# A six-stage general path put under one branch, store queue and buffers of the first stage changed, and the last eight expert jobs computed with the hidden rows turned

### What does this kernel compute?

```
xn   = layernorm(x)                                   # (6250, 256)
h    = xn @ W                                         # four heads of 64
p    = exp(leaky_relu(a_src[src] + a_dst[dst]) - max over edges of dst)
gat  = relu(segment_sum(p / sum(p) * h[src], dst) + bias)
mix  = gelu((q @ (k^T v)/N + xn) @ w1 + b1) @ w2 + b2 + xn   # q, k, v from xn @ w_qkv
x1   = x + gat + mix
z    = layernorm(x1) * gamma + beta
best two experts of 8 by z @ Wr + br, their softmax weights w
out  = x1 + sum over the two: w_e * (gelu(z @ W1[e] + fb1[e]) @ W2[e] + fb2[e])   # hidden width 512
```

### What does the change do?

Three things are changed. The stores of turned tiles go out from GpSimd in place of SyncE, from six buffers in place of four; all loads of x are issued ahead of the source indices, and the normalising runs five tiles ahead in place of three. A dense job computes its hidden values already turned (weights stationary, the tile's rows moving), in two banks by turns, with the bias given to ScalarE's Gelu as a column; VectorE's bias addition, TensorE's transposes of the hidden rows and ScalarE's copy of them fall away for these eight jobs, and one load fetches the bias columns as single values. The general path's six stages become functions that one block calls under one branch per engine; between them, inside the branch, the engines meet by a semaphore. Not shown: the other engines' bodies, which are like the two shown, and the stages' own text, which is moved but the same.

```diff
-            xn4 = sb("xn4", [P, 4, D], c=ph)
-            xnT4 = in_W2(4224, 4 * D).rearrange("p (u k n) -> p u k n", u=4, k=KT)
+            xn6 = in_W2(6656, 6 * D).rearrange("p (u n) -> p u n", u=6)
+            xnT6 = sb("xnT6", [P, 6, KT, P], c=ph)
...
-                    def keep_xnT(t):
-                        sp.wait_ge(xnT_ready, t + 1)
-                        sp.dma_start(xnT_dram[t], xnT4[:, t % 4]).then_inc(xnT_out[t % 4], 16)
-
...
-                    load_x(2)
-                    load_x(3)
+                    for c in range(2, CHUNKS):
+                        load_x(c)
...
-                    for c in range(4, CHUNKS):
-                        load_x(c)
-                    for t in range(NT):
-                        keep_xnT(t)
-                        if t % CHUNK == 4 and t > CHUNK:
-                            keep_rows(t // CHUNK - 1)
-                        if t == 3 * CHUNK:
+                    for c in range(CHUNKS):
+                        keep_rows(c)
+                        if c == 2:
                             sp.wait_ge(local_ready, GT)
                             sp.dma_start(local_dram.rearrange("(k p) e -> p k e", p=P), local[:]).then_inc(local_out, 16)
-                    keep_rows(CHUNKS - 1)
                     sp.wait_ge(table_out, 16 * CHUNKS)
-                    for v in range(4):
-                        sp.wait_ge(xnT_out[v], 16 * len(range(v, NT, 4)))
+                    for v in range(6):
+                        sp.wait_ge(xnT_out[v], 16 * len(range(v, NT, 6)))
                     sp.wait_ge(local_out, 16)
 
                 @block.gpsimd
@@ -553,6 +544,9 @@
                     pool.wait_ge(limits_set, 1)
                     for g in bounds:
...
+                    for t in range(NT):
+                        pool.wait_ge(xnT_ready, t + 1)
+                        pool.dma_start(xnT_dram[t], xnT6[:, t % 6]).then_inc(xnT_out[t % 6], 16)
...
-                        if t >= 4:
-                            act.wait_ge(xnT_out[t % 4], 16 * (t // 4))
-                            act.wait_ge(h_done, t - 3)
-                        act.activation(xnT4[:, t % 4], psA[t % 2][:, 0:KT * P].rearrange("p (k n) -> p k n", k=KT), ACT.Copy).then_inc(xnT_ready, 1)
+                        if t >= 6:
+                            act.wait_ge(xnT_out[t % 6], 16 * (t // 6))
+                            act.wait_ge(h_done, t - 5)
+                        act.activation(xnT6[:, t % 6], psA[t % 2][:, 0:KT * P].rearrange("p (k n) -> p k n", k=KT), ACT.Copy).then_inc(xnT_ready, 1)
...
-                        if t % CHUNK == 2 and t // CHUNK + 1 < CHUNKS:
+                        if t % CHUNK == 0 and t // CHUNK + 1 < CHUNKS:
...
-                        if t == CHUNK + 2:
-                            normalised(2)
+                        if CHUNK + 2 <= t < CHUNK + 5:
+                            normalised(t - CHUNK)
                         mean_variance(t)
                     for t in range(NT):
                         if t + 2 * CHUNK < NT:
                             moments(t + 2 * CHUNK)
-                        if t % CHUNK == 3 and t // CHUNK + 1 < CHUNKS:
+                        if t % CHUNK == 1 and t // CHUNK + 1 < CHUNKS:
                             inverse_deviations(t // CHUNK + 1)
-                        if t + 3 < NT:
-                            normalised(t + 3)
+                        if t + 5 < NT:
+                            normalised(t + 5)
                         if t + 2 * CHUNK < NT:
                             mean_variance(t + 2 * CHUNK)
...
+            hidden_cols = cells(5800, NE * HK).rearrange("p (e c) -> p e c", c=HK)
...
+            def hidden_of(a):
+                return hidT if a % 2 == 0 else hid[:].rearrange("p (c n) -> p c n", c=HK)
+
+            def hidden_bank(a):
+                return (ps_up, ps_hT)[a % 2]
...
+                    def hidden_columns():
+                        sp.dma_start(hidden_cols, fb1.rearrange("e (c p) -> p e c", p=P), allow_slow_non_contiguous=True).then_inc(cols_in, 16)
...
+                            dve.wait_ge(bias_in[n % 4], 32 * bias_count[n] - 16 * (a // 4 + 1))
...
-                            if jobs_with(s - 1):
+                            if jobs_with(s - 1) and jobs_with(s - 1)[1] != "dense":
...
+                    def dense_gelu(n, a):
+                        act.wait_ge(up_done, n + 1)
+                        act.wait_ge(cols_in, 16)
+                        if a == 0:
+                            act.wait_ge(down_done, n_dense)
+                        if a == 1:
+                            act.wait_ge(h_turned, n_dense)
+                        if a >= 2:
+                            act.wait_ge(down_done, n - 1)
+                        for c in range(HK):
+                            last = act.activation(hidden_of(a)[:, c], hidden_bank(a)[:, c * P:(c + 1) * P], ACT.Gelu, bias=hidden_cols[:, a, c:c + 1])
+                        last.then_inc(gelu_done, 1)
+
...
-                            if jobs_with(s - 2):
+                            if jobs_with(s - 2) and jobs_with(s - 2)[1] != "dense":
...
-                            for c in range(KT):
-                                last = pe.matmul(ps_up[:, :], xdT[:, c], W1_f[:, a, c], start=(c == 0), stop=(c == KT - 1))
+                            if a == 0:
+                                pe.wait_ge(hb_ready, n_dense)
+                            if a == 1:
+                                pe.wait_ge(hT_ready, n_dense)
+                            if a >= 2:
+                                pe.wait_ge(gelu_done, n - 1)
+                            for c in range(HK):
+                                for k in range(KT):
+                                    last = pe.matmul(hidden_bank(a)[:, c * P:(c + 1) * P], W1_f[:, a, k, c * P:(c + 1) * P], xdT[:, k],
+                                                     start=(k == 0), stop=(k == KT - 1))
...
-                        pe.wait_ge(hT_ready, n + 1)
+                        if kind == "dense":
+                            pe.wait_ge(gelu_done, n + 1)
+                        else:
+                            pe.wait_ge(hT_ready, n + 1)
...
-                                last = pe.matmul(ps_small[:, down_at], hidT[:, c], W2_f[:, a, c], start=(c == 0), stop=(c == HK - 1))
+                                last = pe.matmul(ps_small[:, down_at], hidden_of(a)[:, c], W2_f[:, a, c], start=(c == 0), stop=(c == HK - 1))
...
-        with phase() as (ph, sem):
+        def sem(name):
+            return nc.alloc_semaphore(name)
+
+        stage_met = sem("stage_met")
+
+        src_v = edge_src.rearrange("(b p j) -> b p j", p=P, j=GB)
+        dst_v = edge_dst.rearrange("(b p j) -> b p j", p=P, j=GB)
+
...
-            with nc.Block() as block:
-                @block.sync
-                def _(sp):
-                    with sp.If(general_value(sp) == 1):
...
+        def meet(eng, n):
+            eng.drain()
+            eng.sem_inc(stage_met, 1)
+            eng.wait_ge(stage_met, 5 * n)
+
+        with nc.Block() as block:
+            @block.sync
+            def _(sp):
+                with sp.If(general_value(sp) == 1):
+                    key_values["sync"](sp)
+                    meet(sp, 1)
+                    mixing["sync"](sp)
+                    meet(sp, 2)
+                    edges["sync"](sp)
+                    meet(sp, 3)
+                    routing["sync"](sp)
+                    meet(sp, 4)
+                    experts["sync"](sp)
+                    meet(sp, 5)
+                    collecting["sync"](sp)
...
+            @block.gpsimd
+            def _(pool):
+                with pool.If(general_value(pool) == 1):
+                    meet(pool, 1)
+                    meet(pool, 2)
+                    edges["gpsimd"](pool)
+                    meet(pool, 3)
+                    routing["gpsimd"](pool)
+                    meet(pool, 4)
+                    meet(pool, 5)
+                    collecting["gpsimd"](pool)
```

More of the change, by code:

```diff
@@ L464, in gps_layer @@
             x_in = [sem(f"x_in{c}") for c in range(CHUNKS)]
-            xnT_out = [sem(f"xnT_out{v}") for v in range(4)]
+            xnT_out = [sem(f"xnT_out{v}") for v in range(6)]
             table_out, local_out = sem("table_out"), sem("local_out")
@@ L1235, in _ @@
                                 block_bias(job[0], job[2], job[3])
+                            if job and job[0] == NT + 8:
+                                hidden_columns()
                             if job and job[1] == "dense":
@@ new lines, in on_scalar @@
+            def on_scalar(act):
+                for i in range(NT):
+                    rows = tile_rows(i)
+                    act.wait_ge(kv_biased, i + 1)
+                    if i >= 1:
+                        act.wait_ge(kv_var, i)
+                    act.activation(kvsq[0:rows, 0:1], kvx[0:rows, 0:1], ACT.Square).then_inc(kv_squared, 1)
```

(182 more changed lines are left out.)

1385 lines of the change are left out of this document (605 added, 780 removed).

### Where does the old version spend its time?

One profiled execution on the slowest core, in us unless ns is written; L12 is line 12 of the kernel. 1 busy time (PEld: TensorE's weight loads), 2 busy tenths in 40 slices (PEclk: granted clock), 3 DMA queues, 4 the chain that ended last, 5 costly groups with the idle time before them and its releaser, 6 DMA issues. The chain is left out here.

```text
span 2397.4 us, 36533 instructions
## 1 busy us (share of the span) xinstructions
PE 1892.4 (79%) x9170; PEld 1443.1 (60%) x9171; DVE 1634.8 (68%) x3702; ACT 945.7 (39%) x1494; POOL 1685.3 (70%) x1824
## 2 busy tenths in 40 slices
PE   4839999787778778767888888888867788888863
PEld 3627777566566666556666666666655566666642
DVE  5748888668778877866766666676656566665662
ACT  3523333236554554534443443344323333433220
POOL 0067777777777777777777777777777777777771
PEclk9969999888777777779999999999989899899987
DMA  8486655876666666667777777787767777787772
GB/s 231 162 156 175 168 161 156 252 220 182 178 182 177 179 178 176 169 185 196 196 199 195 203 192 200 199 217 201 199 191 204 195 205 198 206 211 197 195 232 67
DMA packets 298848, 454.53 MB, mean 190 GB/s; under 512 B 83488, under 2 KB 197649, under 8 KB 298111
## 3 DMA queue, kind: packets, MB, share of 16 engines
q0 software_dynamic: 85248, 237.14, 38.1%
q1 hardware_dynamic: 204092, 203.60, 29.0%
q10 hardware_dynamic: 9282, 11.22, 1.5%
HBM read 393.82 MB, written 62.13 MB: 190 GB/s over the span
## 5 line engine op out<-in xcount | busy, mean ns | idle before, releaser
L1267 POOL DMA_INDIRECT rows_g<-node_table,src_all x1568 | 1489.1, 950 | 477.9 <-issue 467.8
L1821 PE MATMUL psB<-rows_g,pick_e 128*128 128x260 f32 x3136 | 913.9, 456 | 306.8 <-issue 266.0
L1821 PEld LDWEIGHTS psB<-rows_g,pick_e 128*128 128x128 f32 x3136 | 707.0, 231 | 471.3 <-issue 336.4
L1691 ACT ACTIVATE pick_n<-local_row 128x1024 bf16<-128x1024 bf16 x196 | 207.1, 1057 | 748.4 <-PE psA L1810 729.2
L1348 DVE TENSOR_TENSOR rows_g<-rows_g,psD 128x2048 f32<-128x2048 f32 x196 | 446.3, 2277 | 0.0
L1337 DVE TENSOR_TENSOR p_both_e<-rows_g,psD 128x64 f32<-128x64 f32 x196 | 43.4, 222 | 395.2 <-DMA rows_g<-node_table,src_all 388.6
L1323 DVE TENSOR_TENSOR pick_e<-psD,slot_all 128x1024 f32<-128x1024 f32 x196 | 236.5, 1207 | 0.0
L1687 ACT ACTIVATE local_row<-local_row,minus_id 128x1024 bf16<-128x1024 bf16 x196 | 222.5, 1135 | 27.3 <-DMA local_row<-local_dram 20.6
L1856 PE MATMUL psC<-W_f,xnT 128*128 x468 | 222.0, 597 | 6.6 <-DVE hid L1380 6.6
L1895 PEld LDWEIGHTS psD<-W_f,hidT 128*128 128x128 f32 x936 | 178.8, 191 | 75.4 <-issue 57.0
L1895 PE MATMUL psD<-W_f,hidT 128*128 x936 | 222.0, 380 | 0.0
(11 more groups left out here) (292 smaller groups left out, 2318.8 us busy)
## 6 DMA issues: line engine op xcount, KB each, us to landing
local_row<-local_dram SPq DMA_DIRECT2D x196, 256.0 KB, 3.7
acc<-in_L_ffn_b_dram SPq DMA_DIRECT2D x125, 256.0 KB
rows_g<-node_table,src_all POOLq DMA_INDIRECT x1568
acc<-in_L_ffn_b_dram SPq DMA_DIRECT2D x125, 128.0 KB
xin<-sent_dram SPq DMA_DIRECT2D x117, 128.0 KB
set_dram<-xn SPq DMA_DIRECT2D x117, 128.0 KB
xnT<-xnT_dram SPq DMA_DIRECT2D x96, 128.0 KB
node_table<-acc SPq DMA_DIRECT2D x7, 924.0 KB
```

Source lines behind the costliest of these rows:

```text
L1267: pool.indirect_dma_start(out=rows_g[:, r, j], out_offset=None, in_=node_table, in_offset=bass.IndirectOffsetOnAxis(ap=src_all[:, g, j:j + ...
L1691: act.activation(pick_n[:], local_row[:, r], ACT.Relu, bias=1.0, scale=-1.0).then_inc(pick_n_ready, 1)
L1821: last = pe.matmul(ps_sum[s % 2][:, 0:AW], pick_e[:, s % SLOTS, j], rows_g[:, s % RING, j, 0:AW], start=(j == 0), stop=(j == EG - 1))
```

### What were the times without the change?

| | |
|---|---|
| median of three runs | 2402.75 us (2401.38 to 2405.33) |
| the profiled execution | 2399.23 us, its span 2397.4 us |
| granted TensorE clock, mean | 0.88 |
| TensorE matmuls busy | 1892.4 us, 79% |
| VectorE busy | 1634.8 us, 68% |
| ScalarE busy | 945.7 us, 39% |
| GpSimd busy | 1685.3 us, 70% |
| GpSimd's gathers of node rows (L1267) | 1568, 1489.1 us, 950 ns each |
| memory read and written | 393.82 MB and 62.13 MB, 190 GB/s |

### Faster or slower?

| | before | after |
|---|---|---|
| median of four runs | 2402.07 us (2400.02 to 2405.33) | 2364.77 us (2361.57 to 2366.38) |
| profiled execution's span | 2397.4 us | 2359.5 us |
| granted TensorE clock, mean | 0.88 | 0.886 |

A forecast was written before the change was run, and what follows sets the result against it. The long middle was taken as paced by GpSimd's gathers, unchanged; savings lay on the path that sets the end. 2402.75 - 7 (first stage) - 5 (dense jobs) - 20 (end) + 2 (bias load) = 2372.75, about 2372 us, range 2360 to 2384.

The forecast's parts named there:

- the first stage's size: First stage: ScalarE's 9.95 us wait for a turned tile's late store should nearly go; counted as 7 us saved.
- the combining that was held to be fixed: Before the last chain: VectorE's combining of gathered rows, fed by GpSimd, does not end earlier.
- the guessed loss: Mid loop: loading 4,096 single bias values in SyncE's queue can hold back a job's input; 2 us lost.
- The end, counted at 20 us: After tile 0's store: one block in place of six saves five stage steps, up to 22 us, less one longer jump.
- The dense jobs, counted at 5 us: Fifth job's result to tile 0's store: 13.7 us becomes about 8 us, down product and result alternating; 5 us saved.
- The strongest way to the other side: Layout or single-value load slows each of 1,568 gathers by 0.04 us, adding 63 us, about 2434 us; slower: chance 0.03.

### Why was the prediction right or wrong?

The main cause of the 37.3 us (2402.07 to 2364.77 us) is the stretch after all work. Between the issue of the last store and the end of the span, the kernel before took 28.7 us to walk past six stages it does not run, and the changed kernel takes 8.3 us. With only this part of the change the kernel took 2379.4 us beside 2399.94 us, 20.5 us less. The prediction was 2372 us, range 2360 to 2384; the direction and the order of the terms held, and the time came out 7 us below the forecast, inside the range. In the traces the saving is 37.9 us where the sum had 30: 4.1 us more in the first stage, 0.8 us in the last chain, 0.4 us at the end, and 2.6 us in the middle, where 2 us of loss were set and 0.6 us were gained. The steps that missed are the first stage's size, the combining that was held to be fixed, and the guessed loss. No step asked what TensorE's clock would be in the last chain, so that this term came out near its size is in part luck.

- **The end, counted at 20 us: held, 20.4 us in the trace.** The step was to read one passage from stage to stage off the first boundary (4.35 us of VectorE), multiply by five, and take a little off for the longer jump. What a passage is made of was shown afterwards. With six branches in one block the end took 21.9 us, 2.7 us for each further branch; with five empty blocks added it took 13.6 us, 1.1 us for each. Instruction fetches came with the branches (23 packets with six branches, 24 before, 9 in the changed kernel) and not with the empty blocks (10). So most of the saving is the load of the switch, the branch and the code fetched at its target, which were not told apart, and less of it the meeting and the clearing.
- **The first stage, counted at 7 us: 11.1 us, the mis-sized term.** The step took only the one wait of 9.95 us, for a store that SyncE had issued late because it was still issuing loads of x. That wait was real: with only the stores moved to GpSimd's queue it fell to 3.8 us in five pieces, and the last maxima of the stage came 8.3 us earlier. The step counted the two further buffers only towards this wait, and not what they do for the rate. With the whole part (six buffers, five tiles ahead, loads of x first) the stretch from the fifth tile's copy to the maxima shrank from 81.6 to 72.9 us, and with the stores moved alone it stayed at 82.5 us. From 60 to 100 us the granted clock was 1.00 in place of 0.89 and 0.93, and how much of the gain it made is open. It also left out a cost on the other side: GpSimd, busy with stores until 102.4 us, could start its reduction only 5.96 us later. Before, it had stood in wait for 105 us and started at once. That and a step to the main stage longer by 1.0 us took back 4.6 us. With the stores moved alone the kernel gained only 4.0 us, with the whole first-stage part 10.9 us.
- **The dense jobs, counted at 5 us: 5.8 us in the chain, and 8.6 us as a part alone.** The picture was right: up products run ahead, and down product and result alternate, 2.5 us a pair. From the result of the fifth job to tile 0's store, the forecast's own marks, 13.70 us became 8.53 us; from the end of the last combining to the store, 14.22 us became 8.45 us. (The forecast had 13.7 less 8 us, and counted 5.) About 1.8 us of this is the clock: the kernel before was granted 0.50 during its last up product, which took 3.78 us where the same matmuls took 1.98 us at 1.00. The changed kernel had 1.00 throughout. Two further kernels with the same text up to the last store (branches or empty blocks added behind it) had 0.84 and 0.72 and took 10.03 and 11.34 us for this stretch, and all four kernels with the old jobs took 13.86 to 14.22 us. So the gain in this chain lay between 2.5 and 5.8 us, with the clock. Whether the old jobs bring the low clock with them is open: in all four kernels with them the last up product took 2.58 to 3.78 us. What failed is the sentence that the combining does not end earlier. Its last start came 5.1 to 5.4 us after the issue of the last gather in the four kernels with the old dense jobs, and 3.1 to 3.6 us in the four with the new. The new jobs no longer load a 256 KB bias row each among the last gathers; that this is the reason was not tried apart.
- **The load of single bias values, set at 2 us lost: not borne out, and not refuted.** One load fetches the dense jobs' bias columns as 4,096 single values. It took 0.44 us to issue and 7.8 us to land, and no wait names it. From first to last gather the middle took 2221.1 us before and 2222.6 us after, 1.5 us more. In three kernels with neither the changed dense jobs nor the whole first-stage part (the kernel before, the general path alone in one block, the stores moved alone) the gathers of node rows span 2136.4 to 2136.9 us from first to last; in the other five 2138.8 to 2144.5 us, and one of these has the first-stage part without the load (2139.0 us). Two of those five do not differ from the changed kernel in any text ahead of the end, and still lie 5.7 and 3.6 us above it. So there is a small loss in the middle, the load is not the whole of it, and its cause and size stay open. The forecast's net for the middle is right only to a few us because two steps missed against each other: 1.5 us more to the last gather, and 2.1 us less from there to the last combining.
- **The parts and the sum.** Alone they gain 20.5, 10.9 and 8.6 us, 40.0 us; together 37.3 us. The intervals of the parts (17.0 to 25.0, 6.7 to 14.6 and 5.3 to 10.8 us) are wider than this difference of 2.7 us, so it asks for no cause. One may be this: with the dense jobs alone the end took 25.6 us in place of 28.7 us, and these 3.1 us cannot be had again once the end is 8.3 us long.

The strongest way to the other side, a slowdown of every gather, did not come: 1,568 gathers at 949 ns each, before 950 ns.

### What carries over to other kernels?

Look at what stands behind the last store. A stretch with no busy engine but with fetches of instructions is the walk past code that is not run, and one branch around all of it is cheaper than one per part. When a queue's work moves to an idle engine, check what that engine does next: it may have used its idle time to get ready, and moving 49 stores to it cost here 3.5 us at the one operation that others wait for. A wait at the start of a pipeline and the pipeline's rate are two costs: removing most of the wait left the rate as it was, and the rate changed only with more buffers, more tiles ahead and earlier loads together. And look at the granted clock on both sides before a short stretch is compared: here it made up to 2.9 us in a chain of 8.45 us.

### What did the runs show of the hardware?

- GpSimd's reduction over partitions started 5.91 to 6.22 us after the end of its last store in all five kernels where stores came right before it, although its data had been ready for 3.7 to 3.9 us; after a wait of 105 us it started 0.14 us after its data. The Trainium skill, "GPSIMD Engine Reference", section "2.1 Instruction dispatch", says that the first call of a freshly loaded GpSimd routine pays an instruction load of about 6 us that no instruction in the profile shows. The measured 5.9 to 6.2 us agree; that such a load is what happens here was not tried apart.
- In the same five kernels GpSimd's first operation of the next stage came 6.2 us after this reduction's end, and in the other three 5.1 us.
- A branch past a stage, with the load of its switch, cost 2.7 us, far more than the 1.1 us for a whole block with 16 semaphores cleared and five engines meeting.
- The eight matmuls of one dense job's down product took 1.99 us at a granted clock of 1.00 (in the changed kernel) and 3.78 us at 0.50 (with five empty blocks added behind it).
- Text that is equal up to the end, run in three kernels, gave middles that differ by up to 6.9 us from first to last gather (2222.6, 2226.1 and 2229.5 us). A difference of a few us in such a stretch, from one profile, is not to be explained.
